# Cross attention of a six-stage decoder: the heads of a pair on two row tiles of TensorE, for the maxima and for the scores

## The edit

For both kinds the stacked rows of a head are cut in two. Four products of parts (64 rows) are the main piece, the other two with the three rows of the maximum are the rest (35 rows). The even head of a pair lies on partitions 0 to 63, the odd one on 64 to 127, the main pieces in `q` and `k`, the rests in `qr` and `kr`. The maxima use the main piece alone, two heads in two matmuls that follow each other, into two banks of the ring; the jobs are planned in pairs, and the first job of a pair waits for its bank but issues nothing. The scores of a pair take four matmuls (two main, two rest, which accumulate) in place of two. A load takes 12 DMAs in place of 4. The number of reductions on VectorE, of exponentials and of sums with the values is the same, and the ring keeps its three banks.

```diff
--- before.py
+++ after.py
+class PairedHeads:
+
+
+
+
+    MAIN, REST, FULL = 4 * HD, 2 * HD, 2 * HD + 3
+    Q_SLOTS = (0, 0, 1, 1, 0, 2)
+    STORES_Q, STORES_K = 6, 3
+    LOADS = 4 + 8
+
+    def __init__(self, nc, sb, sem, name, keys, causal):
+        self.keys, self.causal = keys, causal
+        self.tiles = [(at, min(P, keys - at)) for at in range(0, keys, P)]
+        self.U = 2 * len(self.tiles)
+        parts = -(-keys // 512)
+        cuts = [keys * c // parts for c in range(parts + 1)]
+        self.chunks = [(cuts[c], cuts[c + 1] - cuts[c]) for c in range(parts)]
+        self.NM = TT * 4 * parts
+        self.q, self.qr = ([sb(f"{name}_{x}{u}", [P, 2, T], BF16) for u in range(2)] for x in ("q", "qr"))
+        self.k, self.kr = ([sb(f"{name}_{x}{u}", [P, 2, keys], BF16) for u in range(2)] for x in ("k", "kr"))
+        self.V = sb(f"{name}_V", [P, len(self.tiles), H, SH])
+        self.y = sb(f"{name}_y", [P, TT, D])
+        self.dq = nc.dram_tensor(f"{name}_q_parts", (B, H, 6, HD, T), BF16, kind="Internal").ap()
+        self.dk = nc.dram_tensor(f"{name}_k_parts", (B, H, 3, HD, keys), BF16, kind="Internal").ap()
+        self.loaded = [sem(f"{name}_loaded{u}") for u in range(2)]
+        self.s_const = sem(f"{name}_const")
...
+    def rows(self, a, count):
+        return slice(a * 4 * HD, a * 4 * HD + count)
...
+    def store(self, sp, b, half, parts_q, parts_k, stored):
+        for slot, part in enumerate(self.Q_SLOTS):
+            sp.dma_start(self.dq[b, half * 8:half * 8 + 8, slot], parts_q[:, part, :]).then_inc(stored, 16)
+        for part in range(3):
+            sp.dma_start(self.dk[b, half * 8:half * 8 + 8, part], parts_k[:, part, :]).then_inc(stored, 16)
+
+    def load(self, sp, b, g, u):
+
+        q = self.dq[b, 4 * g:4 * g + 4].rearrange("(p a) r f t -> a (r f) p t", a=2)
+        kk = self.dk[b, 4 * g:4 * g + 4].rearrange("(p a) r f t -> a (r f) p t", a=2)
+        for a in range(2):
+            sp.dma_start(self.q[u][self.rows(a, self.MAIN)], q[a, 0:4 * HD]).then_inc(self.loaded[u], 16)
+            sp.dma_start(self.qr[u][self.rows(a, self.REST)], q[a, 4 * HD:]).then_inc(self.loaded[u], 16)
+            lo = a * 4 * HD
+            sp.dma_start(self.k[u][lo:lo + 2 * HD], kk[a, 0:2 * HD]).then_inc(self.loaded[u], 16)
+            sp.dma_start(self.k[u][lo + 2 * HD:lo + 4 * HD], kk[a, 0:2 * HD]).then_inc(self.loaded[u], 16)
+            sp.dma_start(self.kr[u][lo:lo + HD], kk[a, 2 * HD:]).then_inc(self.loaded[u], 16)
+            sp.dma_start(self.kr[u][lo + HD:lo + 2 * HD], kk[a, 0:HD]).then_inc(self.loaded[u], 16)
...
             if n == 0:
-                beside += self.maxima(1) + [Job("chain", 1)]
+                beside += self.pairs_of(1) + [[Job("chain", 1)]]
             if n + 2 < B * self.CALLS:
-                beside += self.maxima(n + 2) + [Job("chain", n + 2)]
+                beside += self.pairs_of(n + 2) + [[Job("chain", n + 2)]]
             if n == 0:
-                beside[-9:-9] = self.rows(1)
+                beside[-5:-5] = [[job] for job in self.rows(1)]
...
-                beside.insert((at + 1) * (len(beside) - at) // (len(extra) + 1) + at, job)
+                beside.insert((at + 1) * (len(beside) - at) // (len(extra) + 1) + at, [job])
             first = 3
-            for at, job in enumerate(beside):
-                slots[first + at * (len(slots) - first) // len(beside)].append(job)
+            for at, jobs in enumerate(beside):
+                slots[first + at * (len(slots) - first) // len(beside)] += jobs
...
+    def pairs_of(self, n):
+        jobs = self.maxima(n)
+        return [jobs[j:j + 2] for j in range(0, len(jobs), 2)]
...
+    def shift_rows(self, h):
+        lo = h % 2 * 4 * HD + PairedHeads.REST
+        return slice(lo, lo + 3)
...
-        th, chunk = divmod(j, len(kind.chunks))
-        t, h = divmod(th, 4)
+        tp, rest = divmod(j, 2 * len(kind.chunks))
+        chunk, a = divmod(rest, 2)
+        t, h = tp // 2, 2 * (tp % 2) + a
...
         if what == "max":
-            mm = pe.matmul(dst[:, 0:N], kind.q[u][0:Heads.ROWS, h, t * P:(t + 1) * P],
-                           kind.k[u][0:Heads.ROWS, h, at:at + N], start=True, stop=True)
-            if kind.causal:
-                mm = pe.matmul(dst[:, N - P:N], self.k.identb[:], self.k.mask_qk[:], start=False, stop=True,
-                               skip_group_check=True)
+            if j % 2 == 0:
+                return
+            first = self.job[("max", n, j - 1)]
+            pair = (first, job)
+            for a in range(2):
+                half = kind.rows(a, kind.MAIN)
+                mm = pe.matmul(self.ring(pair[a])[:, 0:N], kind.q[u][half, h // 2, t * P:(t + 1) * P],
+                               kind.k[u][half, h // 2, at:at + N], start=True, stop=True)
+                if not kind.causal and a == 0:
+                    mm.then_inc(self.ring_full[first.bank], 1)
+            for a in range(2 if kind.causal else 0):
+                mm = pe.matmul(self.ring(pair[a])[:, N - P:N], self.k.identb[:], self.k.mask_qk[:], start=False,
+                               stop=True, skip_group_check=True)
+                if a == 0:
+                    mm.then_inc(self.ring_full[first.bank], 1)
         elif what == "row":
             n, h = job.at
             for t in range(TT):
-                mm = pe.matmul(dst[Heads.ROWS:Heads.FULL, t * P:(t + 1) * P], self.m3[:, t * 4 + h, :],
+                mm = pe.matmul(dst[self.shift_rows(h), t * P:(t + 1) * P], self.m3[:, t * 4 + h, :],
                                self.k.identb[:], start=True, stop=True)
...
-        for a in range(2):
-            mm = pe.matmul(self.bank[0:kn, 2 * (pair % 2) + a, 0:hi - lo],
-                           kind.k[u][0:Heads.FULL, 2 * pp + a, at:at + kn],
-                           kind.q[u][0:Heads.FULL, 2 * pp + a, lo:hi], start=True, stop=True)
+        for keys, queries, count in ((kind.k[u], kind.q[u], kind.MAIN), (kind.kr[u], kind.qr[u], kind.FULL)):
+            for a in range(2):
+                half = kind.rows(a, count)
+                mm = pe.matmul(self.bank[0:kn, 2 * (pair % 2) + a, 0:hi - lo], keys[half, pp, at:at + kn],
+                               queries[half, pp, lo:hi], start=count == kind.MAIN, stop=count != kind.MAIN)
         if kind.causal:
...
-                act.activation(self.kind(n).q[self.buffer(n)][Heads.ROWS:Heads.FULL, h, :],
-                               src[Heads.ROWS:Heads.FULL, :], ACT.Copy).then_inc(free, 1)
+                rows = self.shift_rows(h)
+                act.activation(self.kind(n).qr[self.buffer(n)][rows, h // 2, :], src[rows, :], ACT.Copy)\
+                   .then_inc(free, 1)
```

More of the change, by code:

```diff
@@ L2400, in __init__, with clear @@
         self.what, self.at, self.bank, self.turn = what, at, None, None
+class PairedHeads:
[21 more added lines that the diff above has]
+        return slice(a * 4 * HD, a * 4 * HD + count)
+    def clear(self, pool):
+        pool.memset(self.V[:, :, :, HD:HD + 1], 1.0).then_inc(self.s_const, 1)
+        pool.memset(self.V[:, :, :, HD + 1:SH], 0.0).then_inc(self.s_const, 1)
+        at = 2
+        for u in range(2):
+            for a in range(2):
+                pool.wait_ge(self.s_const, at)
+                lo = a * 4 * HD + self.REST
+                pool.memset(self.kr[u][lo:lo + 3], 1.0).then_inc(self.s_const, 1)
+                at += 1
+        pool.wait_ge(self.s_const, at)
+    CONSTANTS = 6
+    def store(self, sp, b, half, parts_q, parts_k, stored):
[14 more added lines that the diff above has]
+            sp.dma_start(self.kr[u][lo + HD:lo + 2 * HD], kk[a, 0:HD]).then_inc(self.loaded[u], 16)
@@ L2403 @@
 class Cross:
-    RING = 3
+    RING, STORES = 3, 9
     CALLS = 2 * NG
@@ L2417, in __init__ @@
         self.bank = ps("bank", [P, 8, 512])
-        self.own = Heads(nc, sb, sem, "own", T, True)
-        self.con = Heads(nc, sb, sem, "con", LC, False)
+        self.own = PairedHeads(nc, sb, sem, "own", T, True)
+        self.con = PairedHeads(nc, sb, sem, "con", LC, False)
         self.ln = Norm(nc, k, sb, sem)
@@ L2548, in store @@
     def store(self, sp, b, half, kind):
[L2549 to L2554, removed]
+        at = (0, T, 2 * T) if kind is self.own else (2 * T, 3 * T, self.N)
+        kind.store(sp, b, half, self.parts[:, :, at[0]:at[1]], self.parts[:, :, at[1]:at[2]], self.stored[kind][half])
     def split_done(self, b, half, piece):
@@ L2569, in load @@
             sp.wait_ge(self.scored, self.pairs[n - 3])
-        sp.wait_ge(self.stored[kind][g // 2], (b + 1) * Split.STORES * 16)
-        Split.load_queries(sp, kind.dq, b, g, kind.q[u], kind.loaded[u])
-        Split.load_keys(sp, kind.dk, b, g, kind.k[u], kind.loaded[u])
+        sp.wait_ge(self.stored[kind][g // 2], (b + 1) * self.STORES * 16)
+        kind.load(sp, b, g, u)
     def load_context(self, sp, b):
@@ L2624, in pe_job @@
                 b, g = n // self.CALLS, self.group(n)
```

(8 more changed lines are left out.)

## What the kernel has to compute

```python
def _L1_xattn_ref(x, cross_input, Wk, bk, Wq, bq, Wv, bv, Wck, bck, Wcq, bcq, Wcv, bcv, Wp, bp):
    ...
    scale = np.float32(1.0 / np.sqrt(D))
    q = _heads(x @ Wq + bq)
    ...
    att = jnp.einsum('bhqd,bhkd->bhqk', q, k) * scale
    att = jnp.where(causal[None, None], att, -jnp.inf)
    y = jnp.einsum('bhqk,bhkd->bhqd', jax.nn.softmax(att, axis=-1), v)
    ...
    attc = jnp.einsum('bhqd,bhkd->bhqk', qc, kc) * scale
    y = y + jnp.einsum('bhqk,bhkd->bhqd', jax.nn.softmax(attc, axis=-1), vc)
    y = y.transpose(0, 2, 1, 3).reshape(x.shape[0], T, C)
    return y @ Wp + bp
```

## The kernel as it stood

| what | value |
|---|---|
| time, median of 3 (lowest to highest) | 3333.77 us (3330.25 to 3335.84) |
| the profiled execution: its own time, its span | 3334.34 us, 3332.6 us |
| TensorE busy (share of the span) | 2773.2 us (83%) |
| VectorE busy | 1924.4 us (58%) |
| ScalarE busy | 1241.0 us (37%) |
| GpSimd busy | 423.5 us (13%) |
| DMA, mean over the span | 59 GB/s |

### One profiled run, no edit

How to read it: one execution, slowest core, us unless ns; L and a number is a source line. 1 busy time by engine, 2 the same in 40 slices (tenths; PEclk the granted TensorE clock), 3 DMA queues, 4 the chain that set the end, 5 groups by cost and what they waited for, 6 DMA issues and landing times. The chain is left out here.

```text
span 3332.6 us, 41212 instructions
## 1 busy us (share of the span) xinstructions
PE 2773.2 (83%) x14956; PEld 1616.4 (49%) x14956; DVE 1924.4 (58%) x3722; ACT 1241.0 (37%) x2050; POOL 423.5 (13%) x234
## 2 busy tenths in 40 slices
PE   5888888898879669993577787689999999999968
PEld 4666666666646558882233332233333343343336
DVE  5666666667634411114466554667767767777485
ACT  2232323323223112221143344156656656656620
POOL 0000000000011221111333111532023005000000
PEclk8999999999979689996688888799999999999989
DMA  1000000000020555552121121522224113212000
GB/s 44 15 12 14 12 14 12 18 9 18 0 87 1 128 187 183 187 164 80 48 67 27 48 66 43 148 65 78 42 41 116 37 40 94 72 30 49 1 27 26
DMA packets 158517, 195.71 MB, mean 59 GB/s; under 512 B 21341, under 2 KB 138729, under 8 KB 158377
## 3 DMA queue, kind: packets, MB, share of 16 engines
q1 hardware_dynamic: 154632, 183.57, 20.6%
q0 software_dynamic: 3744, 10.26, 0.8%
HBM read 140.36 MB, written 53.43 MB: 58 GB/s over the span
## 5 line engine op out<-in xcount | busy, mean ns | idle before, releaser
L2807 DVE TENSOR_REDUCE xa_part<-xa_bank 128x1 f32<-128x400 f32 (+5 forms) x1280 | 630.3, 551 | 206.5 <-PE xa_bank L2644 150.6
L2893 ACT ACTIVATE xa_pr<-xa_bank 128x1024 f32<-128x1024 f32 (+4 forms) x544 | 494.8, 947 | 316.6 <-PE xa_bank L2705 206.2
L2644 PE MATMUL xa_bank<-xa_con_k,xa_con_q 96*128 96x400 bf16 (+1 forms) x1024 | 299.3, 342 | 14.6 <-DMA xa_con_k<-con_k_parts 2.3
L2705 PE MATMUL xa_bank<-xa_con_q,xa_con_k 99*128 99x512 bf16 (+1 forms) x832 | 245.9, 381 | 7.3 <-ACT xa_pr L2893 7.0
L2644 PEld LDWEIGHTS xa_bank<-xa_con_k,xa_con_q 96*128 96x128 bf16 x1024 | 88.9, 97 | 307.5 <-DVE xa_part L2807 193.3
L2728 PE MATMUL xa_bank<-xa_pr,xa_con_V 128*32 128x512 f32 (+1 forms) x1664 | 224.7, 609 | 0.6 <-ACT xa_pr L2893 0.6
L1471 ACT ACTIVATE ex_hT<-ex_bank,ex_b 128x256 f32<-128x256 f32 x184 | 77.3, 471 | 306.0 <-PE ex_bank L1313 306.0
L1810 DVE TENSOR_REDUCE sa_at_part<-sa_bank 128x1 f32<-128x512 f32 x256 | 158.8, 682 | 48.7 <-PE sa_bank L1665 48.6
L1903 ACT ACTIVATE sa_at_pr<-sa_bank 128x1024 f32<-128x1024 f32 x128 | 125.4, 1024 | 136.2 <-PE sa_bank L1696 135.8
L411 PE MATMUL ga_bank<-ga_X,ga_kTn 128*128 128x256 f32 x768 | 175.3, 381 | 0.0
L1313 PE MATMUL ex_bank<-ex_xgT,ex_W 128*128 128x256 f32 x736 | 165.2, 383 | 0.9 <-DVE ex_xgT L1411 0.9
(11 more groups left out here) (413 smaller groups left out, 4680.7 us busy)
## 6 DMA issues: line engine op xcount, KB each, us to landing
ex_W<-in_ex_w SPq DMA_DIRECT2D x46, 1024.0 KB, 5.5
con_k_parts<-xa_parts SPq DMA_DIRECT2D x24, 400.2 KB
xa_con_k<-con_k_parts SPq DMA_DIRECT2D x16, 600.4 KB, 8.1
ga_w<-in_ga_w SPq DMA_DIRECT2D x16, 448.0 KB
xa_con_k<-con_k_parts SPq DMA_DIRECT2D x16, 400.2 KB, 9.7
sa_q_parts<-sa_parts SPq DMA_DIRECT2D x48, 128.0 KB
sa_sa_q<-sa_q_parts SPq DMA_DIRECT2D x16, 384.0 KB, 3.9
own_q_parts<-xa_parts SPq DMA_DIRECT2D x48, 128.0 KB
```

The costliest lines, as they stand in the source:

```text
L2644: mm = pe.matmul(dst[:, 0:N], kind.q[u][0:Heads.ROWS, h, t * P:(t + 1) * P], kind.k[u][0:Heads.ROWS, h, at:at + N], start=True, stop=True)
L2705: mm = pe.matmul(self.bank[0:kn, 2 * (pair % 2) + a, 0:hi - lo], kind.k[u][0:Heads.FULL, 2 * pp + a, at:at + kn], kind.q[u][0:Heads.FULL, ...
L2807: dve.reduce_max(self.part[:, t, h, chunk:chunk + 1], src[:, 0:N], axis=AX).then_inc(free, 1)
L2893: act.activation(self.pr[0:kn, pair % 4, :, 0:hi - lo], self.bank[0:kn, r:r + 2, 0:hi - lo], ACT.Exp, scale=self.SCALE).then_inc(self.weig ...
```

## On the chip

Change in run time: +2.7%.

The changed kernel took 3423.75 us (median, 3420.47 to 3425.83) against 3332.9 us before (median of four executions): 1.0271 times as long, 95% interval 1.0254 to 1.0289. The profiled execution has a span of 3422.1 us, 89.5 us more than before.

A forecast was written before the change was run, and what follows sets the result against it. It took TensorE and VectorE as both nearly full in the context calls. 37 us from context key tiles and some 8 us from causal calls and transitions, less a little for loads, made about 43 us: 3290 us, range 3240 to 3345.

The forecast's parts named there:

- The halves of the rows overlap.: Context maxima on TensorE: two run side by side on row halves, 0.43 us less per key tile before other limits.
- the stated way to a slower kernel: Row halves don't run side by side: each of 416 context score pairs takes 0.44 us more, about 3515 us; slower: 0.21.
- Pairs in a ring of three banks leave VectorE one reduction of 0.52 us as cover.: Context key tiles: while TensorE waits, VectorE has one reduction of cover, so not all of the 0.43 us comes through.
- A key tile loses 0.18 us, 208 of them 37 us.: Context calls: a key tile falls from 2.90 to about 2.72 us; 13 key tiles in 16 calls give 37 us.
- The scores: four matmuls for two, no gain, no loss; the causal calls gain 8 us.: Scores run side by side by twos at unchanged cost; causal calls and transitions, half their maxima's cost gone, give some 8 us.
- Twelve DMAs per load may land late.: Loads: the twelve DMAs per load may land later and cost a little; no separate size given.

## Looking back

### Why the prediction was wrong

Forecast were 3290 us in a range of 3240 to 3345; measured were 3423.75 us. The main cause is that the maxima are planned and issued in pairs from a ring of three PSUM banks. With nothing but that added to the kernel before, on its 96 rows, it took 3432.8 us, 98 us more. With the pairs taken out of the changed kernel, 38 us came back, 3423.8 to 3386.2 us: 23 us when each maximum was issued as soon as its own bank was free, and 15 us more when the maxima were also planned one at a time. With masks on 64 rows in both, taking the pairs out was worth 67 us, 3408.3 to 3341.4 us. The second cause is the switch between matmuls on 64 rows and masks on 128 rows in the causal calls. With pairs taken out, masks on 64 rows (half of the mask left out of the computation) brought 45 us, 3386.2 to 3341.4 us. In the kernel before, whose other matmuls stay at 96 and 99 rows, the same smaller masks put the switch in and cost 53 us. With pairs and mask switches removed and the row halves kept, the kernel took 3341.4 us, 1.0033 times the kernel before. The two costs don't simply add up: in the changed kernel masks on 64 rows brought only 15 us. Pairs have half as many switches around the maxima; that the waits hide a part as well was not tried by itself.

Point by point:

- *The halves of the rows overlap.* Right. Two maxima of 400 columns occupy TensorE for 0.18 us together, where one took 0.17 us before. The Trainium skill, "TensorEngine Tiling (Array Packing)", Key Properties, says that different tiles can load weights and multiply in parallel; the trace agrees. So the stated way to a slower kernel, halves in series and some 3515 us, was not what happened.
- *Pairs in a ring of three banks leave VectorE one reduction of 0.52 us as cover.* The mechanism was named, and then priced at almost nothing, in a key tile put at 2.72 us. This is the step that failed. From the end of the reduction that frees the second bank to the first reduction of the new pair it is 0.51 us at full clock and 0.67 at half of it, while the reduction left as cover lasts only 0.48 us more; so every pair comes late. At full clock two reductions took 1.08 us per pair, against 0.96 when their results stand ready; at half the clock, in the first context maxima, they took 1.24 us, with 0.19 us of idle time behind each pair. While TensorE waits for the second bank, the scores and sums behind it wait too. A key tile (from one group of value sums to the next) with six maxima took 3.46 us, and 3.24 with the same plan and each maximum issued by itself; one with four took 2.81 and 2.72. The plan in pairs adds its own loss, since key tiles of four and six replace five and six: VectorE stands idle for 0.67 us in one of four, where the scores come ahead of the first pair. A steady context call, one with few other jobs in it, took 41.8 us before and 44.5 us after, of which 2.0 us are the wait (42.5 us without it) and 1.3 us the plan (41.2 us without both).
- *A key tile loses 0.18 us, 208 of them 37 us.* Mis-sized even without pairs. The forecast took a key tile with five reductions, in which TensorE ended last, for all 13 of a call. The last key tile has no maxima to save on, and in a steady call of the kernel before 5 of the 11 stretches from one group of sums to the next hold six maxima; there VectorE already ends last. With maxima issued and planned singly, five took 2.76 us (2.90 before) and six 3.24 us (3.25 before). A steady context call went from 41.8 to 41.2 us only. All context calls together did not get shorter (745 us against 742): where projections on the full array stand between the maxima and the scores, the switch costs there as well, and a key tile took 3.86 us in place of 3.56.
- *The scores: four matmuls for two, no gain, no loss; the causal calls gain 8 us.* Right for the context calls, where a pair of scores still takes 0.43 to 0.45 us. Wrong for the causal ones, which lost 14 us in the changed kernel and 35 us with single maxima. There each maximum and each pair of scores is followed by a mask on the full array, and around such a change of size the weight load no longer overlaps: starts of 128 columns lie 0.16 us apart, not 0.06. With the masks on 64 rows in the kernel before, where nothing else is on row tiles, the starts are 0.16 us apart as well. The same section of the Trainium skill, "TensorEngine Tiling (Array Packing)", says that a change of tiling mode drains the engine; the trace agrees, at about 0.10 us each way.
- *Twelve DMAs per load may land late.* Hardly any loss seen. From 2110 us on none of the longest waits of the changed kernel, down to 5 us in total, is for a load. Ahead of that, TensorE waited once for the first causal load, 23.0 us against 20.3 before, and its first maximum still started 3 us earlier than before (2098.1 against 2101.1 us).

Open: every other kernel measured here reaches the first eviction of sums, where ScalarE first copies a call's sums out of PSUM, later than the kernel before, by 6 to 14 us, and in each of them the first part of the stage shows a lower granted clock (1.0 stands for the 2.4 GHz level, 0.5 for 1.2 GHz). The windows table from 2120 to 2170 us, the clock being the third value from the end, of the kernel before:

```profile
2120.00:2170.00 50.00, 38.24 (x166) 16.38 (x170) 40.31 (x93) 5.96 (x11) 19.75 (x7) 0.81 0.63 152
```

and of the changed one:

```profile
2120.00:2170.00 50.00, 34.25 (x138) 12.64 (x135) 33.33 (x63) 6.25 (x9) 22.60 (x8) 0.56 0.48 117
```

With pairs and mask switches removed it was 0.52, and the first eviction came 9.5 us late, which is nearly all of the 11 us that are left. Whether the clock makes this part longer, or the waits make both, was not tried by itself. Masks on 64 rows also may overlap with work on the other half, so the 45 us can hold a little more than the switch.

### What to carry to other kernels

Taking two buffers at a time from a ring of three leaves one buffer of work as cover; compare that work with the whole way from a freed buffer to the next result, including what the producer does in between, before pricing it at zero, and compare at both clocks. An idle time of 0.03 us can hide a larger loss, since reductions that stand ready overlap a little and late ones don't: count from start to start. Count how many of the slots are already bound by the other engine, and not only the one slot that was read. When small matmuls are put on row tiles, look for full-array matmuls between them (masks, projections): each change of size cost about 0.10 us here. Putting them in one row-tile size removed that for the masks; putting them next to each other, so that there are fewer changes, was not tried by itself.

### What the runs showed of the hardware

- Two bf16 matmuls on rows 0 to 63 and 64 to 127, into two PSUM banks, start within 0.01 us of each other and occupy TensorE about as long as one: 0.18 us for 400 columns, 0.22 us for 512, at a granted clock of 1.00.
- Between a matmul on 96 rows and one on 128 rows nothing is lost (starts 0.06 us apart for 128 columns); between 64 and 96 or 128 rows, either way, the starts are 0.16 us apart.
- Making a mask matmul smaller, from 128 to 64 rows, made the whole kernel before 53 us slower: it was then of another size than the matmuls around it.
- Reductions of 400 columns take 0.57 us each on VectorE and start 0.48 us apart when their inputs stand ready; one that has to wait starts only behind the end of the one ahead.
